# Inverse norms of a spectral attention stage: root and reciprocal on two engines, or one power on GpSimd

## The chip, the cores and the metric

The kernel runs on one core of a Trainium2 chip. A core has TensorE (PE, matmuls), VectorE (DVE), ScalarE (ACT), GpSimd (POOL) and SyncE (SP, which starts the transfers here); they run side by side, each through its own list of instructions in order, and wait for one another by semaphores. The metric is the device time of one execution in microseconds, the median of several.

## The reference

The input is x, 1024 tokens by 256. A first layer works on the layer norm of x; a second one is causal softmax attention and a gated MLP on the layer norm of the result. The change is in the first:

```python
q = (x @ W_q.T).reshape(B, S, H, hd)          # H = 16 heads of hd = 16
kv = (x @ W_kv.T).reshape(B, S, H, hd)
qf, kvf = fft(q), fft(kv)                     # along the head's 16 values
qf = qf / sqrt(sum(abs(qf) ** 2))             # per token and head
kvf = kvf / sqrt(sum(abs(kvf) ** 2))
kvf = cumsum(kvf, axis=1)                     # over the tokens
values = ifft(qf * kvf).real
x = x + values.reshape(B, S, D) @ W_o.T
```

So each token has 32 norms, 16 of q and 16 of kv, and each spectrum is divided by its own.

## The kernel before

The 1024 tokens are NT = 8 tiles of 128 tokens, one token per partition. The Fourier matrices are folded into the weights ahead, so that one matmul (`project_qk`, L631) gives the 512 spectral values of q and kv of a tile. Everything around the change is one loop over n, written out by hand on each engine, in which tile n is at one stage, tile n - 1 at the next, and so on:

- ScalarE squares the spectra of tile n (`square`, L953), and at the start of the turn takes the roots of the sums of tile n - 1 (L996, `norm` from `ss`).
- VectorE does, in this order: `energy(n - 1)` (L1196, sums of the squares, `ss`, 128x32), `norm_u(n - 4)` (L1247, L1248), `multiply(n - 2)` (L1222 to L1229, the complex product of q and the running sum; its last two instructions, L1227 and L1229, work within `region_d`), `unit(n - 1)` (L1202, the reciprocal of `norm`, and L1207, twice, the division of kv and of q), then `norms(n - 3)` (L1240 to L1243, residual and layer-norm statistics).
- TensorE does `project_qk(n + 1)`, `project_o(n - 3)` (L664), `turn_u(n - 4)` (L675), `turn_prod(n - 2)` (L654) and `cumulate(n - 1)` (L639, L645: the running sum over tokens by a triangular matrix). `cumulate` waits for `unit`.
- GpSimd sets two constants for ScalarE, then the rows of ones in `k_stack` (L1110) and `vals` (L1113), then adds each tile's kv to a sum (`add_to_sum`, L1120), and in between scales four halves of the attention's weights (`scale_attn`, L1123). Later it makes the third parts of the projections (L1143).

The loop's last turns already hold the second layer's first projections (`project_part`, L693). Their results are split into three bf16 parts: `first_part` on ScalarE (L982), `rest_of` on VectorE (L1257), `second_part` on ScalarE (L977), the difference on GpSimd (L1143). SyncE stores them to `spread` (L514) and loads them back as `q_stack` and `k_stack` (L504), from which attention's first matmul (L739) reads.

The tiles `ss`, `norm` and `inv_norm` have two buffers each, by the tile's parity.

Of the kernel before, what the change touches and what calls it, by code (L numbers as in the profile page):

```python
# [6 lines left out]
P = 128  # L7
S = 1024
D = 256
H = 16  # L10
# [3 lines left out]
NT = S // P  # L14
# [20 lines left out]
ALU = mybir.AluOpType  # L35
ACT = mybir.ActivationFunctionType
# [232 lines left out]
def seq_preln_kernel(nc, x, xt, wq, wkv, wo_t, ln, fwq_t, fwk_t, fwv, fwo, a, b, win_t, wup_t,  # L269
                     wdown_t, consts, out):  # L270
    with ExitStack() as ctx:
        def sb(name, shape, dt=F32):
            return ctx.enter_context(nc.sbuf_tensor(name, shape, dt))

        def sem(name):
            return ctx.enter_context(nc.semaphore(name))
# [27 lines left out]
        def placed(name, shape, base, offset=0):  # L304
# [26 lines left out]
        f_q = region_e.take(NI, D)  # L331
        f_k = region_e.take(NI, D)
# [14 lines left out]
        ss = sb("ss", [P, 2, 2 * H])  # L347
        norm = sb("norm", [P, 2, 2 * H])
        inv_norm = sb("inv_norm", [P, 2, 2 * H])
# [7 lines left out]
        stds2 = sb("stds2", [P, NT])  # L357
        scales = sb("scales", [P, NT])
        eps = sb("eps", [P, 2])
        std1, scale1, bias1 = sb("std1", [P, NT]), sb("scale1", [P, NT]), sb("bias1", [P, NT])  # L360
        u = region_d.take(2, D)
        base = sb("base", [P, NT, D])
# [81 lines left out]
        centered, sq_ready, kvn_ready, qn_ready, sum_ready = (  # L444
            sem(n) for n in ("centered", "sq_ready", "kvn_ready", "qn_ready", "sum_ready"))
# [6 lines left out]
        ss_ready, norm_ready, var2_ready, std2_ready = (  # L452
            sem(n) for n in ("ss_ready", "norm_ready", "var2_ready", "std2_ready"))
# [10 lines left out]
        pool_steps, eps_set = sem("pool_steps"), sem("eps_set")  # L464
# [469 lines left out]
        def _(act):  # L934
# [44 lines left out]
            def first_part(n):  # L979
                hf, c, w = PROJECTIONS[n]  # L980
                act.wait_ge(pe_proj, n + 1)
                nc.scalar.copy(part[w][hf][:, 0, c * BANK:(c + 1) * BANK], PART_BANKS[n % 4]).then_inc(part1, 1)  # L982
# [8 lines left out]
            nc.scalar.activation(std1[:, 0:1], eps[:, 0:1], ACT.Sqrt)  # L991
            read_weights()
            for n in range(NT + 4):
                if 0 <= n - 1 < NT:
                    act.wait_ge(ss_ready, n)
                    nc.scalar.activation(norm[:, (n - 1) % 2, :], ss[:, (n - 1) % 2, :], ACT.Sqrt)\  # L996
                        .then_inc(norm_ready, 1)
                if 0 <= n - 4 < NT:
                    scale_u(n - 4)
                for part_n in CAST_SOON.get(n, ()):  # L1000
                    first_part(part_n)
                if n < NT:
                    square(n)
                if 0 <= n - 4 < NT:
                    read_ut(n - 4)
                if n == 1:
                    read_output()
                if n == 2:
                    read_m()
                if 0 <= n - 2 < NT:  # L1010
                    read_pt(n - 2)
                for part_n in SPLIT_TURNS.get(n, ()):
                    second_part(part_n)
                if 0 <= n - 3 < NT:
                    act.wait_ge(var2_ready, n - 2)
                    nc.scalar.activation(stds2[:, n - 3:n - 2], mv2[:, n - 3, 1:2], ACT.Sqrt, bias=eps[:, 1:2],
                                         scale=1 + RMS_EPS).then_inc(std2_ready, 1)
                if n == 5:
                    act.wait_ge(pe_wu, 1)
                    act.wait_ge(ld_ln, 16)  # L1020
                    for i in range(NI):
                        nc.scalar.activation(w_u[:, i, 0:D], b8[7][:, i * D:(i + 1) * D], ACT.Copy,
                                             scale=lnw[:, 0, i:i + 1]).then_inc(wu_ready, 1)
                        nc.scalar.activation(w_u[:, i, D:D + R], a_sb[:, i, :], ACT.Copy,
                                             scale=lnw[:, 1, i:i + 1]).then_inc(wu_ready, 1)
                for part_n in CAST_LATE.get(n, ()):
                    first_part(part_n)
                if n == NT + 2:
                    read_values(0)
                    read_values(1)  # L1030
# [73 lines left out]
        @block.gpsimd  # L1104
        def _(pool):
            nc.gpsimd.memset(eps[:, 0:1], LN_EPS).then_inc(eps_set, 1)
            nc.gpsimd.memset(eps[:, 1:2], LN_EPS * RMS_EPS).then_inc(eps_set, 1)
            pool.wait_ge(eps_set, 2)
            pool.wait_ge(centered, 2 * NI)
            nc.gpsimd.memset(k_stack[KROWS:KROWS + MROWS, :, :, :, :].rearrange("p g c j n -> p (g c j n)").bitcast(F32),  # L1110
                             TWO_MINUS_ONES).then_inc(pool_set, 1)
            pool.wait_ge(pool_set, 1)
            nc.gpsimd.memset(vals[:, :, :, R:VW], 1.0).then_inc(pool_set, 1)  # L1113

            def add_to_sum(t):
                pool.wait_ge(kvn_ready, t + 1)
                if t >= 2:
                    pool.wait_ge(sum_ready, t - 1)
                before = kv_sum[:, t, :] if t >= 2 else qkn[:, 0, D:2 * D]
                nc.gpsimd.tensor_tensor(kv_sum[:, t + 1, :], before, qkn[:, t % 2, D:2 * D], ALU.add).then_inc(sum_ready, 1)  # L1120

            def scale_attn(w, i):
                nc.gpsimd.tensor_scalar(w[:, i, :], w[:, i, :], lnw[:, 0, i:i + 1], None, ALU.mult)\  # L1123
                    .then_inc(scaled_attn, 1)

            add_to_sum(1)
            add_to_sum(2)
            pool.wait_ge(ld_ln, 16)
            pool.wait_ge(ld_attn, 32)
            scale_attn(f_q, 0)  # L1130
            add_to_sum(3)
            scale_attn(f_q, 1)
            add_to_sum(4)
            scale_attn(f_k, 0)
            add_to_sum(5)
            scale_attn(f_k, 1)
            add_to_sum(6)
            for n in range(2 * NI * NC):
                hf, c, w = PROJECTIONS[n]
                cols = slice(c * BANK, (c + 1) * BANK)  # L1140
                pool.wait_ge(rest1, n + 1)
                pool.wait_ge(part2, n + 1)
                nc.gpsimd.tensor_tensor(part[w][hf][:, 2, cols], rest[:, n % 2, :], part[w][hf][:, 1, cols],  # L1143
                                        ALU.subtract).then_inc(part3, 1)

            steps = Counted(pool_steps)
            pool.wait_ge(ld_b, 16)
            pool.wait_ge(pool_steps, steps.mark(nc.gpsimd.tensor_copy(b_parts[:, 0, :], b_sb)))
            pool.wait_ge(pool_steps, steps.mark(
                nc.gpsimd.tensor_tensor(b_rest, b_sb, b_parts[:, 0, :], ALU.subtract)))  # L1150
            pool.wait_ge(pool_steps, steps.mark(nc.gpsimd.tensor_copy(b_parts[:, 1, :], b_rest)))
            nc.gpsimd.tensor_tensor(b_parts[:, 2, :], b_rest, b_parts[:, 1, :], ALU.subtract).then_inc(bparts_ready, 2)

            for p in range(SPLITS):
                whole_of, high_of, _, i = halves[p]
                pool.wait_ge(pe_pair, 2 * UNIT_STEPS[FREE_AFTER[p]])
                if p == 2:
                    pool.wait_ge(ld_mlp, 16 * MLP_LOADS)
                if p >= 4:
                    ins = nc.gpsimd.tensor_scalar(high_of[:, i, :], whole_of[:, i, :], lnw[:, 1, i:i + 1], None, ALU.mult)  # L1160
                else:
                    ins = nc.gpsimd.tensor_copy(high_of[:, i, :], whole_of[:, i, :])
                ins.then_inc(whigh_ready, 1)

        @block.vector
        def _(dve):
            done = Counted(dve_done)

            def need(value):
                dve.wait_ge(dve_done, value)  # L1170
# [28 lines left out]

            def unit(t):  # L1200
                dve.wait_ge(norm_ready, t + 1)
                need(done.mark(nc.vector.reciprocal(inv_norm[:, t % 2, :], norm[:, t % 2, :])))  # L1202
                if t >= 2:
                    dve.wait_ge(pe_cum, max(3, 2 * (t - 2) + 1))
                    dve.wait_ge(sum_ready, max(1, t - 2))
                for half, made in ((1, kvn_ready), (0, qn_ready)):
                    nc.vector.tensor_tensor(  # L1207
                        qkn[:, t % 2, half * D:(half + 1) * D].rearrange("p (h s) -> p h s", s=HD),
                        PSUM_QK[t % 3][:, half * D:(half + 1) * D].rearrange("p (h s) -> p h s", s=HD),
                        inv_norm[:, t % 2, half * H:(half + 1) * H].unsqueeze(2).broadcast_to([P, H, HD]),  # L1210
                        ALU.mult).then_inc(made, 1)
# [108 lines left out]
            for kind, number in ORDER:  # L1320
# [7 lines left out]
                of, n = USES[number]  # L1328
# [111 lines left out]
```

## Time and profile before

| | us |
|---|---|
| median of 3 runs | 277.71 |
| lowest, highest | 277.50, 278.36 |
| the profiled execution | 277.24 |
| its span on the core | 275.5 |
| busy: PE, DVE, ACT, POOL | 259.3, 189.0, 140.8, 47.9 |

Times in the rows are microseconds from the start of the span. In a timeline a row of the form "x2" stands for neighbours that are alike; the number behind the start is then from the first one's start to the last one's end. A busy share averages over stages with different limits; the stage of the change is the first 50 us. The times of the profiled execution lie 0.2% under the median.

### The profile page before, as it was taken

What the parts mean: (1) busy time and instruction counts of PE and PEld (TensorE: products, weight loads), DVE (VectorE), ACT (ScalarE), POOL (GpSimd) and SP (SyncE); (2) the same over time, 40 slices, a digit from 0 to 9 for tenths busy, and PEclk for the clock granted to TensorE, in tenths of its full rate; (3) what the DMA queues carried; (4) which work ended last, traced back from release to release, by engine and by line L of the source; (5) the groups of instructions that cost most, each with busy time, mean ns of one, the idle gap of its engine ahead of it and who ended that gap; (6) DMA issues with size and microseconds to landing.
All of it is one profiled execution on the core that took longest, in us unless ns stands there. A gap on an engine that the chain in (4) does not pass through costs nothing.

```text
span 275.5 us, 4743 instructions
## 1 busy us (share of the span) xinstructions
PE 259.3 (94%) x1615; PEld 151.8 (55%) x1615; DVE 189.0 (69%) x639; ACT 140.8 (51%) x249; POOL 47.9 (17%) x38
## 2 busy tenths in 40 slices
PE   3999979979879999999999999999999999999996
PEld 3666756634444443344434432324586777778995
DVE  3069998859969999897879999953575653445111
ACT  2243565634455639648765758687516644334000
POOL 0932430413303500000200269000000000000000
PEclk9999999999999999999999999999999999999999
DMA  6950003697969317800000000000000000000111
GB/s 166 351 191 2 1 0 115 199 342 232 296 198 266 123 40 232 265 5 13 23 3 0 2 3 2 2 2 0 1 2 0 1 2 0 0 0 20 39 43 55
DMA packets 15825, 22.32 MB, mean 81 GB/s; under 512 B 1641, under 2 KB 12873, under 8 KB 15801
## 3 DMA queue, kind: packets, MB, share of 16 engines
q1 hardware_dynamic: 15800, 22.01, 25.7%
q8 instruction: 13, 0.21, 0.3%
q14 instruction: 12, 0.09, 0.1%
HBM read 14.37 MB, written 7.34 MB: 79 GB/s over the span
## 4 chain that ended last, share of the span: by engine, by line
PE 75%; DVE 9%; DMA 5%; ACT 5%; issue 3%; SPq 1%; POOL 1%; DVEq 0%; POOLq 0%; ACTq 0%
PE pv L780 13%; PE pair L870 12%; PE bank L739 12%; PE pair L754 11%; PE bank L916 8%; DMA k_stack<-spread 3%; PE pair L631 3%; PE pair L760 2%; PE pv L870 2%; PE pair L693 2%; ACT region_a L1061 2%; PE pv L693 1%; PE bank L586 1%; PE pair L880 1%; DMA region_a<-in_wq 1%
## 5 line engine op out<-in xcount | busy, mean ns | idle before, releaser
L1267 DVE CUSTOM_DVE_ANT_0 junk<-bank,cst 128x512 bf16<-128x512 f32 (+1 forms) x192 | 95.5, 554 | 13.8 <-PE bank L739 13.2
L1061 ACT ACTIVATE region_a<-pair 128x1024 f32<-128x1024 f32 (+3 forms) x96 | 73.2, 810 | 36.6 <-PE pair L760 26.8
L739 PE MATMUL bank<-k_stack,q_stack 96*128 96x512 bf16 (+1 forms) x192 | 50.2, 330 | 3.0 <-DMA k_stack<-spread 2.6
L754 PE MATMUL pair<-q_stack,k_stack 99*128 99x512 bf16 (+3 forms) x192 | 48.2, 327 | 1.2 <-ACT region_a L1061 0.7
L780 PE MATMUL pv<-region_a,vals 128*32 128x512 f32 (+3 forms) x384 | 41.0, 498 | 0.1
L739 PEld LDWEIGHTS bank<-k_stack,q_stack 96*128 96x128 bf16 x192 | 16.5, 97 | 42.0 <-DVE mpart L1267 30.1
L754 PEld LDWEIGHTS pair<-q_stack,k_stack 99*128 99x128 bf16 x192 | 17.7, 98 | 18.2 <-ACT region_a L1061 8.5
L760 PE MATMUL pair<-later_b,ident_b 128*128 128x128 bf16 x128 | 24.9, 219 | 0.0
L916 PE MATMUL bank<-w_down_hi,hidden 128*128 128x256 f32 x128 | 22.9, 281 | 0.0
L1095 ACT ACTIVATE vals<-pair 128x512 f32<-128x512 f32 x16 | 9.5, 597 | 21.6 <-PE pair L880 21.6
L916 PEld LDWEIGHTS bank<-w_down_hi,hidden 128*128 128x128 f32 x128 | 19.6, 188 | 0.0
L916 PE MATMUL bank<-w_down_lo,hidden 128*128 128x256 f32 x64 | 17.9, 280 | 0.0
L1392 DVE TENSOR_TENSOR vals<-vals,pair 128x512 f32<-128x512 f32 x11 | 7.6, 688 | 13.0 <-ACT vals L1095 13.0
L1267 DVE DVE_READ_ACCUMULATOR2_ANT mpart<- 128x1 f32 x192 | 16.0, 83 | 0.0
L631 PE MATMUL pair<-region_a,x_t 128*128 128x512 f32 x32 | 15.0, 595 | 0.7 <-ACT region_a L938 0.7
L1401 DVE TENSOR_TENSOR region_b<-bank,base 128x256 f32<-128x256 f32 x8 | 3.4, 426 | 17.0 <-PE bank L916 17.0
L780 PEld LDWEIGHTS pv<-region_a,vals 128*32 128x32 f32 x384 | 7.7, 108 | 12.1 <-issue 8.3
L760 PEld LDWEIGHTS pair<-later_b,ident_b 128*128 128x128 bf16 x128 | 12.6, 98 | 2.6
L1143 POOL TENSOR_TENSOR region_c<-rest,region_c 128x512 bf16<-128x512 f32 x8 | 9.2, 1157 | 21.7 <-ACT region_c L977 21.6
L870 PE MATMUL pair<-u_hi,w_in_hi 128*128 128x512 f32 x32 | 12.9, 403 | 0.0
L870 PE MATMUL pair<-u_hi,w_in_lo 128*128 128x512 f32 x32 | 12.7, 397 | 0.0
L870 PE MATMUL pair<-u_lo,w_in_hi 128*128 128x512 f32 x32 | 12.5, 390 | 0.0
(150 smaller groups left out, 407.1 us busy)
## 6 DMA issues: line engine op xcount, KB each, us to landing
spread<-region_c SPq DMA_DIRECT2D x8, 384.0 KB, 2.7
q_stack<-spread SPq DMA_DIRECT2D x8, 384.0 KB, 4.2
k_stack<-spread SPq DMA_DIRECT2D x8, 384.0 KB, 5.0
spread<-region_c SPq DMA_DIRECT2D x8, 256.0 KB, 3.0
x_t<-in_xt SPq DMA_DIRECT2D x2, 512.0 KB, 7.2
region_b<-in_x SPq DMA_DIRECT2D x2, 512.0 KB, 8.4
spread<-region_c SPq DMA_DIRECT2D x8, 128.0 KB, 2.6
region_c<-in_wdown_t SPq DMA_DIRECT2D x2, 512.0 KB, 8.5
```

The source lines that it names most:

```text
L631: last = nc.tensor.matmul(PSUM_QK[t % 3], x_t[:, i, t * P:(t + 1) * P], spec_w[:, i, :], start=(i == 0), stop=(i == NI - 1))
L693: product = nc.tensor.matmul(PART_BANKS[n % 4], weights[:, i, hf * P:(hf + 1) * P], u_t[:, i, c * BANK:(c + 1) * BANK], start=(i == 0), st ...
L739: nc.tensor.matmul(bank[use % RING][:, 0:keys], q_stack[0:KROWS, c, g, j, i % QT * P:(i % QT + 1) * P], k_stack[0:KROWS, g, k, j, 0:keys], ...
L754: last = nc.tensor.matmul(pair[m % 2][:, e, 0:BANK - q0], k_stack[0:KROWS + MROWS, g, b // QT, j, b % QT * P:(b % QT + 1) * P], q_stack[0: ...
L760: last = nc.tensor.matmul(pair[m % 2][:, e, 0:P], ident_b[:, :], later_b[:, :], start=False, stop=True)
L780: last = nc.tensor.matmul(pv[j * VW:(j + 1) * VW, q0:BANK], vals[:, b, g * G + j, :], probs[:, (m + j // 2) % PRING, j % 2, 0:BANK - q0], ...
L870: last = nc.tensor.matmul(out, w[:, i, cols], act[:, i, toks], start=(i == 0 and k == 0), stop=(stop and i == NI - 1 and k == len(passes) ...
L916: last = nc.tensor.matmul(b8[4 + t % 3][:, 0:D], hidden[f][:, part_h, toks], w[:, f, :], start=(f == 0 and k == 0), stop=(f == NF - 1 and ...
L1061: nc.scalar.activation(probs[:, m % PRING, :, 0:columns], pair[m % 2][:, :, 0:columns], ACT.Exp, scale=HD ** -0.5).then_inc(exp_ready, 1)
L1095: nc.scalar.activation(gate[:, n % 4, :], b8[n % 2], ACT.Silu).then_inc(silu_ready, 1)
L1143: nc.gpsimd.tensor_tensor(part[w][hf][:, 2, cols], rest[:, n % 2, :], part[w][hf][:, 1, cols], ALU.subtract).then_inc(part3, 1)
L1267: nc.vector.tensor_tensor_reduce(junk[:, use % RING, 0:keys], bank[use % RING][:, 0:keys], cst[:, mask:mask + keys], 1.0, LOWEST, ALU.add, ...
```

## The change

The sums of squares go to GpSimd, which raises them to the power of minus one half and writes `inv_norm` itself. ScalarE's root and VectorE's reciprocal of it go. The exponent is a tile `minus_half` of 128x32, set by GpSimd at its start. `norm_ready`, on which VectorE's `unit` waits, now comes from GpSimd.

```diff
+        minus_half = sb("minus_half", [P, 2 * H])
...
@@ scalar
             for n in range(NT + 4):
-                if 0 <= n - 1 < NT:
-                    act.wait_ge(ss_ready, n)
-                    nc.scalar.activation(norm[:, (n - 1) % 2, :], ss[:, (n - 1) % 2, :], ACT.Sqrt)\
-                        .then_inc(norm_ready, 1)
...
@@ gpsimd
-            pool.wait_ge(eps_set, 2)
+            nc.gpsimd.memset(minus_half[:, :], -0.5).then_inc(eps_set, 1)
+            pool.wait_ge(eps_set, 3)
...
+            def inverse_norm(t):
+                pool.wait_ge(ss_ready, t + 1)
+                if t >= 2:
+                    pool.wait_ge(qn_ready, t - 1)
+                nc.gpsimd.tensor_tensor(inv_norm[:, t % 2, :], ss[:, t % 2, :], minus_half[:, :], ALU.pow)\
+                    .then_inc(norm_ready, 1)
...
+            inverse_norm(0)
+            inverse_norm(1)
             add_to_sum(1)
+            inverse_norm(2)
             add_to_sum(2)
             pool.wait_ge(ld_ln, 16)
             pool.wait_ge(ld_attn, 32)
-            scale_attn(f_q, 0)
-            add_to_sum(3)
...
+            for t, (w, i) in enumerate(((f_q, 0), (f_q, 1), (f_k, 0), (f_k, 1)), start=3):
+                inverse_norm(t)
+                scale_attn(w, i)
+                add_to_sum(t)
+            inverse_norm(NT - 1)
...
@@ vector
             def unit(t):
                 dve.wait_ge(norm_ready, t + 1)
-                need(done.mark(nc.vector.reciprocal(inv_norm[:, t % 2, :], norm[:, t % 2, :])))
```

GpSimd's list behind its first constants, before (`region_b` holds the sum of kv, `region_a` the divided spectra, `region_e` the attention's weights; ISA is the pair of MODIFY_POOL_CONFIG of the profile):

```order
L1110 MEMSET k_stack 3x8192
L1113 MEMSET vals 128x128x16
L1120 ISA
L1120 TENSOR_TENSOR region_b<-region_a 128x256
L1120 TENSOR_TENSOR region_b<-region_b,region_a 128x256
L1123 TENSOR_SCALAR region_e<-region_e,lnw 128x256
```

and in the changed kernel, where the lines are 2 lower at the sets:

```order
L1108 MEMSET k_stack 3x8192
L1111 MEMSET vals 128x128x16
L1117 ISA
L1117 TENSOR_TENSOR inv_norm<-ss,minus_half 128x32 x2
L1125 TENSOR_TENSOR region_b<-region_a 128x256
L1117 TENSOR_TENSOR inv_norm<-ss,minus_half 128x32
L1125 TENSOR_TENSOR region_b<-region_b,region_a 128x256
L1117 TENSOR_TENSOR inv_norm<-ss,minus_half 128x32
L1128 TENSOR_SCALAR region_e<-region_e,lnw 128x256
```

The powers of tiles 0 and 1 stand behind both sets and the ISA, and each later one ahead of the sum of its own tile.

VectorE's list, the turn n = 4, before:

```order
L1196 TENSOR_REDUCE ss<-region_a 128x32
L1247 RECIPROCAL scales<-stds 128x1
L1248 TENSOR_SCALAR bias<-mv,scales 128x1
L1222 TENSOR_TENSOR region_d<-region_a,pair 128x256
L1224 TENSOR_TENSOR region_d<-region_a,pair 128x128 x2
L1227 TENSOR_TENSOR region_d<-region_d 128x16x7
L1229 TENSOR_TENSOR region_d<-region_d 128x16x7
L1202 RECIPROCAL inv_norm<-norm 128x32
L1207 TENSOR_TENSOR region_a<-pair,inv_norm 128x256 x2
L1240 TENSOR_TENSOR base<-region_b,bank 128x256
```

and in the changed kernel (`energy` is L1202, `multiply` L1227 to L1234, `unit` L1212, `norms` L1245):

```order
L1202 TENSOR_REDUCE ss<-region_a 128x32
L1252 RECIPROCAL scales<-stds 128x1
L1253 TENSOR_SCALAR bias<-mv,scales 128x1
L1227 TENSOR_TENSOR region_d<-region_a,pair 128x256
L1229 TENSOR_TENSOR region_d<-region_a,pair 128x128 x2
L1232 TENSOR_TENSOR region_d<-region_d 128x16x7
L1234 TENSOR_TENSOR region_d<-region_d 128x16x7
L1212 TENSOR_TENSOR region_a<-pair,inv_norm 128x256 x2
L1245 TENSOR_TENSOR base<-region_b,bank 128x256
```

One instruction is gone and the rest stand as they stood; between the sums and the division of the same tile there are now six instructions and GpSimd's power.

## Rows read from the trace of the kernel before

**Rows 1.** The page: TensorE's and the others' busy time; tenths in 40 slices.

```profile
PE 259.3 (94%) x1615; PEld 151.8 (55%) x1615; DVE 189.0 (69%) x639; ACT 140.8 (51%) x249; POOL 47.9 (17%) x38
...
PE   3999979979879999999999999999999999999996
...
DVE  3069998859969999897879999953575653445111
...
PEclk9999999999999999999999999999999999999999
```

**Rows 2.** The chain that ended last, in order: start, us, what.

```profile
16.69 0.43 PE pair L639 x2
...
24.40 0.47 DVE m_block L1188 x2
...
40.55 0.70 PE pair L639 x2
...
46.88 0.53 ACT region_c L977
...
56.86 0.49 PE bank L739 x3
```

**Rows 3.** Timeline of VectorE: start, us, engine, line, operation, out<-in, count, idle before.

```profile
14.43 0.76 DVE L1207 TENSOR_TENSOR region_a<-pair,inv_norm 128x256 f32<-128x256 f32 x2
...
24.80 0.68 DVE L1196 TENSOR_REDUCE ss<-region_a 128x32 f32<-128x512 f32 x1
...
26.43 0.27 DVE L1227 TENSOR_TENSOR region_d<-region_d 128x112 f32<-128x112 f32 x1
...
26.93 0.34 DVE L1202 RECIPROCAL inv_norm<-norm 128x32 f32<-128x32 f32 x1
27.31 0.76 DVE L1207 TENSOR_TENSOR region_a<-pair,inv_norm 128x256 f32<-128x256 f32 x2
27.98 0.41 DVE L1240 TENSOR_TENSOR base<-region_b,bank 128x256 f32<-128x256 f32 x1
...
28.98 0.65 DVE L1196 TENSOR_REDUCE ss<-region_a 128x32 f32<-128x512 f32 x1
...
32.14 0.41 DVE L1240 TENSOR_TENSOR base<-region_b,bank 128x256 f32<-128x256 f32 x1
...
44.57 0.76 DVE L1207 TENSOR_TENSOR region_a<-pair,inv_norm 128x256 f32<-128x256 f32 x2
45.25 0.68 DVE L1257 TENSOR_TENSOR rest<-pv,region_c 128x512 f32<-128x512 f32 x1
```

**Rows 4.** Timeline of TensorE, 10 to 37 us.

```profile
28.18 0.60 PE L639 MATMUL pair<-region_a,cst 128*128 128x256 f32 x2
...
30.76 1.03 PE L664 MATMUL bank<-region_a,region_d 128*128 128x256 f32 x4
...
32.06 0.60 PE L639 MATMUL pair<-region_a,cst 128*128 128x256 f32 x2
...
36.38 0.70 PE L639 MATMUL pair<-region_a,cst 128*128 128x256 f32 x2 [0.28 <-DVE region_a L1207]
```

**Rows 5.** Timeline of ScalarE: the root of one tile.

```profile
25.51 0.23 ACT L996 ACTIVATE norm<-ss 128x32 f32<-128x32 f32 x1 [0.69 <-DVE ss L1196]
```

**Rows 6.** GpSimd: its timeline, line L1120 alone, and groups by line.

```profile
13.89 1.81 POOL L1113 MEMSET vals<- 128x2048 f32 x1
19.27 0.73 POOL L1120 TENSOR_TENSOR region_b<-region_a 128x256 f32<-128x256 f32 x1 [3.57 <-DVE region_a L1207]
...
L1120 POOLq MODIFY_POOL_CONFIG  x2: 21/21/21, 15.6 to 15.7; - x2
L1120 POOL TENSOR_TENSOR region_b<-region_a x1: 731/731/731, 19.3 to 19.3; 128x256 f32<-128x256 f32 x1
...
L1143 POOL TENSOR_TENSOR region_c<-rest,region_c 128x512 bf16<-128x512 f32 x4 | 4.6, 1156 | 10.9 <-ACT region_c L977 10.9
L1123 POOL TENSOR_SCALAR region_e<-region_e,lnw 128x256 f32<-128x256 f32 x4 | 3.7, 927 | 0.0
```

**Rows 7.** L1227 beside GpSimd: timeline of VectorE, and the chain.

```profile
49.20 0.75 DVE L1227 TENSOR_TENSOR region_d<-region_d 128x112 f32<-128x112 f32 x1
...
48.66 1.17 POOL region_c L1143
```

## What I predict, and how

> **What bounds the kernel now.** I read four things in this order. First the busy shares and the slices: TensorE is busy for 94% of the span at its upper clock level, and in the slices of the first 50 us VectorE stands beside it at nines and eights while GpSimd is mostly idle [rows 1]. So there are two candidates for the bound of the stage that the change touches, the normalisation of tiles 0 to 7. Then the chain of waits: from before 24.4 until 40.5 us it runs through VectorE alone, one turn of the loop after the other, and every turn holds one reciprocal of inverse norms; it then passes through TensorE to the first parts of the keys and queries, GpSimd's subtractions, a store and a load of the stacks, and lets attention begin at 56.86 [rows 2]. Whatever shifts that point shifts the 219 us behind it, in which the chain is matmuls and their readers, so I carry a shift at 56.86 to the end one for one.
>
> Third, one turn of VectorE [rows 3], the one with tile 3 as n - 1: the row sums (`energy`) at 24.80, `norm_u`, `multiply` of the tile before until 26.93, the reciprocal at 26.93, the two products of `unit` at 27.31, `norms` at 27.98, and the next `energy` at 28.98. The turn is 4.18 us. Fourth, TensorE's rows: its work is unbroken from 10.41 to 36.1; it first waits for VectorE at 36.38, for 0.28 us [rows 4]. Its own turn, from 28.18 to 32.06, is 3.88 us. So in this stage VectorE leads the chain but TensorE is only 0.3 us behind it per turn.
>
> **What goes.** Per tile a root on ScalarE of 0.23 us [rows 5]. ScalarE is idle around it and on no piece of the chain there, so I cost it at nothing. And per tile a reciprocal on VectorE: from its start at 26.93 to the product at 27.31, 0.38 us [rows 3]. Eight of them are 3.0 us of VectorE, but not 3.0 us of time. Up to tile 4 TensorE's unbroken work would take over: `norms` of tile 2, which starts at 32.14, can't start before TensorE ends its product at about 31.6 [rows 4], so VectorE gets 0.50 us ahead there and no more. Tiles 5 and 6 add 0.38 each, since there TensorE waits. The most that removal can bring is 0.50 + 0.76 = 1.26 us at 40.5, and so 1.2 us in all, 0.4%.
>
> **What comes.** A power on GpSimd for 32 columns, p us long, eight times; a set of `minus_half` (128x32) at the kernel's start, where GpSimd waits for the first weights anyway. No row of the trace shows a power. Below, it is no cheaper than a sum of its shape. GpSimd's sum of 256 columns takes 0.731 us and its difference of 512 columns 1.156 [rows 6]: (1.156 - 0.731) / 256 = 1.66 ns a column and 0.30 us fixed, so 0.30 + 32 x 0.00166 = 0.35 us. Above, I count arithmetic: a power is a logarithm, a product and an exponential, each with a split of the number, a polynomial, and the special cases, some 60 steps as I estimate, up to 120 if digits are carried in pairs. If each step costs what a column of a sum costs (0.053 us per 32 columns), p is 0.30 + 60 x 0.053 = 3.5 us, and 6.7 us with 120 steps. If the steps stay in registers they cost less than a sum, which also reads and writes, and p could be near 1.5. I take 3.5: the row it is made of is the only elementwise rate that GpSimd shows, and a bare sum's time would mean that 60 steps cost nothing. The range keeps 0.35 and 6.7.
>
> The Trainium skill ("GPSIMD Engine Reference", section 7) gives 4 cycles for each step of a dependent chain in fp32 unless the code is unrolled. At the 1.2 GHz of that page's companion ("Advanced Engine Details and Errata", Clock Domains) 60 such steps are 0.2 us a column, an estimate of 6.7 us for 32 columns; no row here shows such a chain.
>
> **The first power starts late.** GpSimd sets `k_stack` and `vals` until 15.70 [rows 6], while the old way had tile 0's products start at 14.43 [rows 3]. Behind the sets stands a pair of MODIFY_POOL_CONFIG at 15.6 and 15.7 [rows 6], and the changed order keeps them ahead of the first power. What they cost is hidden in before: the first sum starts at 19.27, 0.07 us after its operand, so the cost L is between 0 and 3.5 us. I take the middle, 1.7, and keep both ends. Tile 0's power then runs from 17.4 to 20.9, and its products start at 21.0 instead of 14.43. Before, TensorE took them up at 16.69 [rows 2].
>
> The Trainium skill ("GPSIMD Engine Reference", section 2.1) gives about 6 us from MODIFY_POOL_CONFIG to the first use of freshly loaded code. The trace speaks against that size here, as 3.57 us after 15.70 a sum already runs; by 6 us the sum below would be 4.3 us larger.
>
> **The new turn.** In it the power stands in series: `energy` of a tile comes after `unit` of the tile before, the power after `energy`, `unit` after the power. What ran beside it, `norm_u` and `multiply`, is 1.45 us (25.48 to 26.93) [rows 3]. And the last two instructions of `multiply` may not run beside GpSimd: the row of L1227 at 49.20 took 0.75 us and not 0.27, and ended at 49.95, just behind GpSimd's subtraction of 48.66 to 49.83 [rows 7]. They alone of the turn's larger instructions have two operands in SBUF. So with p over about 1.0 they stand behind the power with 0.5 us (26.43 to 26.93). The turn is then: hand-over 0.06, p, L1227 and L1229 0.5, two products 0.71, `norms` 1.0, `energy` 0.6 = p + 2.9. It passes the old 4.18 us at p = 1.3. With 3.5 it is 6.4 us, 2.2 us more than before.
>
> This reading of L1227 agrees with the Trainium skill ("SBUF — State Buffer", on the shared port pair), where a VectorE instruction with two inputs in SBUF and a GpSimd instruction that reads SBUF shut each other out for a whole instruction; without it the turn would be 0.5 us shorter and the sum below some 3.5 us smaller.
>
> **The sum.** Tile 0's products start at 21.0. The next two turns have no `norms`: 5.4 us each (the turn less 1.0), so 31.7 for tile 2. Five turns of 6.4 follow, one of them longer by 0.4 (`spread_m`, at 24.40 in rows 2): 21.0 + 10.7 + 31.9 + 0.4 = 64.0 for tile 7, against 44.57 before [rows 3]. That is 19.4 us. Behind tile 7 come the rests, the second parts and GpSimd's subtractions. Before, the second parts had waited for ScalarE's reads of TensorE until 46.88 though the first rest was done at 45.9 [rows 2, 3]; this slack of 0.9 is absorbed. So +18.5 us at the store, and at 56.86. The other queues are no later: the eighth power ends at 63.5, before GpSimd's first subtraction at 66; the fourth scaling of weights (0.93 us each [rows 6]) follows the power of tile 6 and ends at 58.4, before TensorE's first projection at 59. `add_to_sum` waits as before for the products of its own tile. The span of 275.5 becomes 294.0, and the profiled execution's 277.24, 295.7. Against the median of 277.71 I predict **296.2 us**.
>
> **The rivals.** (a) Faster: p under 0.85 and L near 0. Tile 0 then reaches TensorE at 15.70 + p + 0.06 + 0.44 + 0.06, later than 16.69 by p - 0.43, and TensorE, unbroken until 36, passes that on. With p = 0.36 the gain is the full 1.2 us: 276.5. It is gone at p of 1.2, since from 1.0 on the turn lengthens too; against it speaks that the root alone takes ScalarE 0.23 us with a table, and GpSimd would need its power at the price of a sum. (b) No change: p from 0.85 to 1.3 with L near 0, or a still shorter p with L up to 1.5; VectorE's saving pays for the late start: 277 to 278.5. (c) The code's load decides: p small but L at 3.5. With p of 0.35 the products of tile 0 start at 19.6, TensorE has them at 20.1 and not at 16.69, 3.4 late, and 1.2 come back: 279.9; with p of 1.2, 281.2. Nothing in the profile says where between 0 and 3.5 it lies. (d) The power is long, p of 6.7: the turn is 9.6 us, 5.4 more than before; 3.2 us times 8 beyond my forecast: 322. For it speaks the count of steps if they follow on each other; against it only that a library for whole vectors should overlap them. That the change doesn't do what it says would be a reciprocal or root that stays; the order shows both gone.
>
> **Chances.** Faster (a) 0.07. No change (b) 0.08. Short power with a costly load, or p up to 2 (c and its like, 279 to 285) 0.22. My forecast, p of 2 to 5 (285 to 309) 0.38. The long power (d), 309 to 324, 0.20, and beyond it 0.05. The range reaches from the lower end of (c) to the upper end of (d): 279 to 324, which leaves 0.15 to 0.2 out. A measurement of this kernel tells 0.3%, 0.8 us, from no change. So faster 0.07, same 0.08, slower 0.85.
>
> **What would show it.** The powers' own rows give p: 3.5 if I am right; under 1 and everything else falls too. The gap between the end of the set of `vals` and the first power is L. The start-to-start time of `unit` should be p + 2.9, with L1227 (L1232 in the changed file) at its end behind the power in each turn. The chain between 16 and 64 us should alternate between GpSimd and VectorE, TensorE should show gaps of 2 us and more per turn, and the start of attention should stand near 75.4. If it doesn't move by what `unit` of tile 7 moved, less 0.9, the link to the end is wrong. If TensorE's clock falls in these gaps, its rows of this stage get longer, which my sum leaves out as they are off the chain.

## The result and the profile after

The changed kernel takes 307.39 us (median; 307.21 to 307.49) against 277.90 us for the kernel before in the same comparison: a ratio of 1.1052, 95% interval 1.1029 to 1.1075, and in a second comparison 1.1055 (1.1016 to 1.1093). It is slower by 29.5 us. I had forecast slower by 18.5, 296.2 us, in a range of 279 to 324.

The page of the changed kernel: busy time by engine, tenths in 40 slices of 7.6 us, and the chain that ended last, by line.

```profile
PE 271.8 (89%) x1615; PEld 157.9 (52%) x1615; DVE 186.5 (61%) x631; ACT 139.2 (46%) x241; POOL 91.4 (30%) x47
...
PE   4947859459979689999999999999999999999996
...
DVE  2023444444759959998988799999256546355211
...
POOL 1989788997413305200002010950000000000000
PEclk9997887976999999999999999999999999999999
...
PE 63%; POOL 16%; issue 6%; DVE 5%; DMA 4%; ACT 4%; SPq 1%; POOLq 0%; DVEq 0%; ACTq 0%
```

Against [rows 1], GpSimd has nines where it stood idle, VectorE has twos to fours where it had nines, and TensorE's slices have holes, all within the first 11 slices. Behind them the two pages read alike. GpSimd is now 16% of the chain.

The powers themselves, as the line of `inverse_norm` gives them in the changed kernel (operation, count, ns min/median/max, first and last start):

```profile
L1117 POOL TENSOR_TENSOR inv_norm<-ss,minus_half x8: 5437/5452/5457, 15.5 to 69.6; 128x32 f32<-128x32 f32 x8
L1117 POOLq MODIFY_POOL_CONFIG  x2: 10/10/10, 15.4 to 15.4; - x2
...
  DVE region_a L1212: 35.2, 8
```

One power takes 5.45 us, and VectorE's `unit` waited 35.2 us for the eight. One turn of VectorE, the one of [rows 3], now looks like this:

```profile
36.83 0.68 DVE L1202 TENSOR_REDUCE ss<-region_a 128x32 f32<-128x512 f32 x1
...
38.46 0.27 DVE L1232 TENSOR_TENSOR region_d<-region_d 128x112 f32<-128x112 f32 x1
38.77 0.28 DVE L1234 TENSOR_TENSOR region_d<-region_d 128x112 f32<-128x112 f32 x1
43.20 0.76 DVE L1212 TENSOR_TENSOR region_a<-pair,inv_norm 128x256 f32<-128x256 f32 x2 [4.16 <-POOL inv_norm L1117]
43.88 0.41 DVE L1245 TENSOR_TENSOR base<-region_b,bank 128x256 f32<-128x256 f32 x1
...
44.88 0.65 DVE L1202 TENSOR_REDUCE ss<-region_a 128x32 f32<-128x512 f32 x1
```

The sums are ready at 37.5, `norm_u` and `multiply` are over at 39.0, and then VectorE stands for 4.16 us. The next turn is the same, from 43.20 to 51.10: 7.90 us where it was 4.16 to 4.5. So the turn is a ring: `energy` of a tile, its power, its `unit`, `norms`, and `energy` of the next tile. The chain of the changed kernel shows the ring in the first turns, and further on the link to attention:

```profile
13.61 1.76 POOL vals L1111
...
15.46 5.47 POOL inv_norm L1117
20.93 0.02 issue
20.95 0.76 DVE region_a L1212 x2
21.71 0.60 DVE ss L1202
22.31 0.07 issue
22.38 5.44 POOL inv_norm L1117
...
78.71 1.17 POOL region_c L1149
...
86.89 0.49 PE bank L740 x3
```

Between these rows, from 37.73 to 67.14, the chain goes from one power to the next along GpSimd's own list (scaling, sum, then some 0.8 us of "issue"). GpSimd's timeline says what it waited for in that time, the sums of VectorE, so the ring holds there too:

```profile
45.61 5.45 POOL L1117 TENSOR_TENSOR inv_norm<-ss,minus_half 128x32 f32<-128x32 f32 x1 [0.83 <-DVE ss L1202]
```

`unit` starts for tile 0 at 20.95 and for tile 7 at 75.07, against 14.43 and 44.57 [rows 3]: 6.5 and 30.5 us later. GpSimd's second subtraction is 30.05 us later (78.71 against 48.66 [rows 7]), attention's first matmul 30.03 (86.89 against 56.86 [rows 2]), the span's end 30.2. So the whole loss arises between 15 and 75 us, and nothing behind gives any of it back.

### The profile page after: what moved, and what is told of

It reads as the page before. It is cut to its first block, busy times and chain, and to the rows that moved or that the text cites. A ratio compares the mean times of both kernels' runs of the same rounds, so it can differ in the third digit from the quotient of the medians.

```text
span 305.7 us, 4742 instructions
## 1 busy us (share of the span) xinstructions
PE 271.8 (89%) x1615; PEld 157.9 (52%) x1615; DVE 186.5 (61%) x631; ACT 139.2 (46%) x241; POOL 91.4 (30%) x47
## 4 chain that ended last, share of the span: by engine, by line
PE 63%; POOL 16%; issue 6%; DVE 5%; DMA 4%; ACT 4%; SPq 1%; POOLq 0%; DVEq 0%; ACTq 0%
PE pv L781 11%; PE pair L871 11%; PE bank L740 11%; POOL inv_norm L1117 11%; PE pair L755 10%; PE bank L917 7%; DMA k_stack<-spread 3%; POOL k_stack L1108 2%; PE pair L761 2%; PE pv L871 2%; PE pair L694 2%; PE pv L694 2%; ACT region_a L1058 2%; PE pair L881 1%; POOL region_b L1125 1%
## 5 line engine op out<-in xcount | busy, mean ns | idle before, releaser
L1117 POOL TENSOR_TENSOR inv_norm<-ss,minus_half 128x32 f32<-128x32 f32 x8 | 43.6, 5448 | 7.1 <-DVE ss L1202 7.0
L1212 DVE TENSOR_TENSOR region_a<-pair,inv_norm 128x256 f32<-128x256 f32 x16 | 6.0, 420 | 35.2 <-POOL inv_norm L1117 35.2
L640 PE MATMUL pair<-region_a,cst 128*128 128x256 f32 x16 | 6.9, 518 | 19.3 <-DVE region_a L1212 19.3
L632 PE MATMUL pair<-region_a,x_t 128*128 128x512 f32 x32 | 19.7, 753 | 0.7 <-ACT region_a L939 0.7
L640 PEld LDWEIGHTS pair<-region_a,cst 128*128 128x128 f32 x16 | 2.8, 220 | 21.6 <-DVE region_a L1212 21.6
```

Source lines behind the costliest of these rows:

```text
L632: last = nc.tensor.matmul(PSUM_QK[t % 3], x_t[:, i, t * P:(t + 1) * P], spec_w[:, i, :], start=(i == 0), stop=(i == NI - 1))
L640: nc.tensor.matmul(PSUM_C[:, 0:D], tri, qkn[:, t % 2, D:2 * D], start=True, stop=(t == 0)).then_inc(pe_cum, 1)
L1117: nc.gpsimd.tensor_tensor(inv_norm[:, t % 2, :], ss[:, t % 2, :], minus_half[:, :], ALU.pow)\
```

## The experiments

Ratios are against the kernel before in the same comparison. The first two questions were what a power costs, and whether that alone is the loss.

**The power by itself.** A small kernel without any of the computation:

```diff
+        alone = [(32, ALU.add)] + [(cols, ALU.pow) for cols in (1, 8, 16, 32, 64, 128, 256)] + [
+            (cols, ALU.add) for cols in (1, 32, 256)]
+        beside = [(32, ALU.pow, 40), (512, ALU.add, 24), (64, ALU.pow, 72)]
...
+                nc.gpsimd.tensor_tensor(res[:, 0:cols], a[:, 0:cols], half[:, 0:cols], kind).then_inc(steps, 1)
...
+                for r in range(count):
+                    ins = nc.vector.tensor_tensor(one_c[:, n, :], one_a[:, :], one_b[:, :], ALU.subtract)
```

> A kernel of its own, which leaves the whole computation out and writes zeros: powers and sums on GpSimd alone, at 1 to 256 columns, one with other bases (squares of x), then three of them (power of 32, sum of 512, power of 64) while VectorE runs a row of differences of 128x112 with two operands in SBUF. Theory: the power's price is per column, (5.45 - 0.30) / 32 = 0.16 us, over a fixed 0.3, so 8 columns 1.6 us, 64 columns 10.6, 256 columns 41.5, whatever the bases. Rival: a price per call with few columns in it, so 8 columns cost nearly what 32 do. VectorE beside the power: theory of a lock that is held while operands are read only, one difference is late by a few tenths at the power's start, all others take 0.27 us; rival, the one of my prediction, a lock for the whole instruction: one difference takes 5 us. Beside the sum of 512 columns both expect one difference of some 0.7 us or more.

Its groups by shape (count, then busy us and mean ns; powers and sums of one shape are in one group):

```profile
L47 POOL TENSOR_TENSOR res<-base,half 128x128 f32<-128x128 f32 x1 | 20.8, 20779 | 0.1
...
L47 POOL TENSOR_TENSOR res<-spread_in,half 128x32 f32<-128x32 f32 x1 | 5.4, 5435 | 0.1
...
L47 POOL TENSOR_TENSOR res<-base,half 128x16 f32<-128x16 f32 x1 | 2.9, 2899 | 0.1
L47 POOL TENSOR_TENSOR res<-base,half 128x8 f32<-128x8 f32 x1 | 1.7, 1653 | 0.1
```

From 8 to 128 columns the power grows by (20.779 - 1.653) / 120 = 0.159 us a column over a fixed 0.38; the other set of bases tried (`spread_in`) costs the same 5.43. The price is per column, as expected, and 96 times a sum's 1.66 ns. The rows beside VectorE brought what neither theory had expected:

```profile
92.63 7.50 DVE L74 TENSOR_TENSOR one_c<-one_a,one_b 128x112 f32<-128x112 f32 x40 [88.54 <-POOL res L47]
...
93.98 11.45 POOL L47 TENSOR_TENSOR res<-base,half 128x32 f32<-128x32 f32 x1 [1.38 <-DVE one_c L74]
```

VectorE was not late at all; the power was. VectorE's row of differences ends at 100.13, and the power, begun at 93.98 by the profile, ends at 105.43, 5.3 us behind that, about as long as it takes alone: it stood still until the row was over. The sum of 512 columns and the power of 64 beside the other two rows did the same (4.31 and 22.50 us, ending 1.1 and 10.4 us behind their rows). So an unbroken row of differences with two operands in SBUF keeps GpSimd's work from getting on at all. A second small kernel put a set between the differences:

```diff
+                    ins = nc.vector.tensor_tensor(one_c[:, n, :], one_a[:, :], one_b[:, :], ALU.subtract)
...
+                    nc.vector.memset(gap[:, n, :], 0.0)
```

> A kernel of its own that leaves the whole computation out and writes zeros. VectorE alternates a difference of 128x112 with two operands in SBUF with a set of 128x200, 24 times, and GpSimd starts a power of 32 columns, then a sum of 512, beside such a row. Theory (the power reads its operands in its first tenths of a microsecond and holds nothing while it computes): the power takes 5.4 to 5.8 us and at most one difference is late, by less than 0.5; beside the sum of 512, which reads all along, one difference is late by up to 1 us, or the sum waits for a set and takes a little longer. Rival (a lock for the whole instruction): a difference waits 5 us for the power, or the power waits for the row's end.

```profile
13.88 5.48 POOL L49 TENSOR_TENSOR res<-base,half 128x32 f32<-128x32 f32 x1 [0.80 <-DVE one_c L76]
22.13 1.31 POOL L49 TENSOR_TENSOR res<-base,half 128x512 f32<-128x512 f32 x1 [2.77 <-DVE one_c L76]
```

and of VectorE, two of its differences:

```profile
16.27 0.21 DVE L76 TENSOR_TENSOR one_c<-one_a,one_b 128x112 f32<-128x112 f32 x1
...
22.46 1.11 DVE L76 TENSOR_TENSOR one_c<-one_a,one_b 128x112 f32<-128x112 f32 x1
```

In the midst of the power a difference takes its 0.21 us, as do all beside it, and the power its 5.48. Beside the sum of 512 one difference waits until the sum is done, 1.11 us. So the two exclude each other while operands stream, and a power of 32 columns does not stream for most of its time. That it takes its operands in at its start is my inference; the rows show only that VectorE passes.

**Everything but the power.** The same instruction in the same place as a product:

```diff
-                nc.gpsimd.tensor_tensor(inv_norm[:, t % 2, :], ss[:, t % 2, :], minus_half[:, :], ALU.pow)\
+                nc.gpsimd.tensor_tensor(inv_norm[:, t % 2, :], ss[:, t % 2, :], minus_half[:, :], ALU.mult)\
```

> The changed kernel with a product in place of the power, so the inverse norms are wrong numbers, and everything else, waits, order, operands, is the same. Theory (the power's own time is all of the loss, and behind it stands the gain that TensorE's unbroken work caps): 0.35 us per product, 276.5 us, 1.2 under the kernel before. Rival (the way through GpSimd costs hand-overs, or its place behind the sets, that eat the gain): 277.7 or more.

276.91 us, ratio 0.9947 (0.9926 to 0.9967): 1.5 us faster than before, with 1.2 within the interval. The product takes 0.25 us. The first row of TensorE's timeline behind the start of `project_qk` at 10.63 that has any wait is this one:

```profile
38.77 0.44 PE L676 MATMUL bank<-cst,region_d 128*128 128x128 f32 x2 [0.71 <-ACT region_d L966]
```

Where it had waited for VectorE at 36.38 [rows 4], it no longer does. This is the cap: with 0.38 us per turn taken off VectorE, TensorE's unbroken work bounds the stage. The order, the hand-overs and the place behind the sets cost nothing that the gain does not cover; the power's duration is the whole loss.

**Half the columns.**

```diff
-                nc.gpsimd.tensor_tensor(inv_norm[:, t % 2, :], ss[:, t % 2, :], minus_half[:, :], ALU.pow)\
+                nc.gpsimd.tensor_tensor(inv_norm[:, t % 2, 0:H], ss[:, t % 2, 0:H], minus_half[:, 0:H], ALU.mult)
+                nc.gpsimd.tensor_tensor(inv_norm[:, t % 2, H:2 * H], ss[:, t % 2, H:2 * H], minus_half[:, H:2 * H],
+                                        ALU.pow)\
```

> The changed kernel with the power on 16 of the 32 columns (kv's) and a product on the other 16 (q's, wrong numbers). Theory (price per column, turn = power + 2.4 us): the power is 2.7 us, with the product 3.1 in all, 2.35 shorter eight times: 288.6 us. Rival (a price per call): the power stays near 5.4, 307 to 310. Rival (the turn does not follow the power one for one): between.

289.99 us, ratio 1.0425 (1.0399 to 1.0451), expected 288.6. The two together take 3.1 us, and the turn is 5.55:

```profile
42.60 2.93 POOL L1118 TENSOR_TENSOR inv_norm<-ss,minus_half 128x16 f32<-128x16 f32 x1
...
48.15 2.93 POOL L1118 TENSOR_TENSOR inv_norm<-ss,minus_half 128x16 f32<-128x16 f32 x1
```

With 5.45 us the turn was 7.90, with 3.1 it is 5.55: the turn is the power and 2.45 us. The time follows it too: 2.35 us less per tile, eight tiles, 18.8, and 17.4 measured between the medians. The rest went behind tile 7: from its `unit` to GpSimd's second subtraction it is 4.7 us here (56.66 to 61.39) and was 3.6 (75.07 to 78.71), as the chain now passes there through TensorE, whose first projection behind tile 6 took 3.35 us.

**One tile.** Tiles 1 to 7 go back to root and reciprocal:

```diff
             for n in range(NT + 4):
+                if 1 <= n - 1 < NT:
+                    act.wait_ge(ss_ready, n)
+                    nc.scalar.activation(norm[:, (n - 1) % 2, :], ss[:, (n - 1) % 2, :], ACT.Sqrt)\
+                        .then_inc(norm_ready, 1)
...
-            inverse_norm(1)
...
-            inverse_norm(2)
...
-                inverse_norm(t)
...
-            inverse_norm(NT - 1)
...
+                if t >= 1:
+                    need(done.mark(nc.vector.reciprocal(inv_norm[:, t % 2, :], norm[:, t % 2, :])))
```

> Only tile 0 takes GpSimd's power; tiles 1 to 7 have the root on ScalarE and the reciprocal on VectorE as before. Theory (a serial power in each turn, the start counted once): tile 0's products at 20.95, TensorE's cumulate of tile 0 at 21.4 and not 16.69, 4.7 late, less 0.3 of idle at 36.38: 282.1 us, and 25 us of the loss belong to the other seven. Rival (the late start is most of the loss, the turns overlap with it): 290 or more.

284.25 us, ratio 1.0225 (1.0198 to 1.0252), 6.3 us and not 4.4. The rest, 23 us, belongs to the other seven tiles, 3.3 each; in the profiles the seven turns from `unit` of tile 0 to that of tile 7 grew from 30.1 to 54.1 us, 3.4 each. But 1.9 us were unexplained. The chain of this kernel shows them:

```profile
20.98 0.43 DVE region_a L1214
21.42 0.04 issue
21.46 0.90 PE pair L640 x2
22.36 3.21 PE pair L632 x4
25.58 0.80 PE pv L610 x8
...
26.64 0.43 PE pair L640 x2
...
27.51 1.72 PE pair L632 x4
```

`cumulate` starts at 21.46, as worked out, but it and `project_qk` take 0.90 and 3.21 us; at full clock, a turn later, they take 0.43 and 1.72, so 1.96 more. The stretches say why (PE, PEld, DVE, ACT, POOL busy, then the granted clock):

```profile
16.00:21.00 5.00, 0.81 (x2) 0.00 (x0) 0.02 (x1) 0.00 (x0) 4.95 (x1) 1.00 0.31 114
21.00:26.00 5.00, 4.54 (x13) 2.51 (x13) 4.22 (x12) 0.71 (x2) 0.72 (x1) 0.66 0.00 0
26.00:31.00 5.00, 5.00 (x24) 3.69 (x24) 3.14 (x10) 1.54 (x5) 1.35 (x2) 1.00 0.00 0
```

TensorE stood still for 4.65 us, and the work behind that ran in part at the lower level, 1.2 GHz: a mean of 0.66 over 5 us. The test is to fill the gap:

```diff
+                if n == 1:
+                    for k in range(5):
+                        nc.tensor.matmul(b8[7], ident, cst[:, C_IDFT:C_IDFT + BANK], start=True, stop=True)
                 if 0 <= n - 1 < NT:
                     cumulate(n - 1)
```

> The kernel in which tile 0 alone takes the power, with five matmuls of no use (128x512, fp32, 4.3 us) ahead of TensorE's first cumulate, in its gap of 4.65 us. Theory (the 1.9 us by which that kernel was slower than worked out are the low clock of 0.66 behind the gap, on the chain): 1.9 us less, ratio 1.0155 in place of 1.0225. Rival (something else of the late start): no change, or 1.024 if the useless matmuls run into the next work.

> The kernel in which tile 0 alone takes the power, once more, as the partner of the one with useless matmuls: ratio 1.0225 by both theories.

With it 283.09 us, ratio 1.0163 (1.0138 to 1.0188), without it 285.24 us and 1.0246 (1.0219 to 1.0273) in the same comparison: 2.2 us less, and the matmuls of the stage have their full-clock times:

```profile
21.87 0.70 PE L640 MATMUL pair<-region_a,cst 128*128 128x256 f32 x2
22.40 1.88 PE L632 MATMUL pair<-region_a,x_t 128*128 128x512 f32 x4
```

**The clock in the changed kernel.** There the projections behind tile 6 are hit. TensorE's timeline of the changed kernel has the first at 69.52, and the chain gives it 3.41 us, where in the kernel before the same four matmuls took 1.72 (at 41.68):

```profile
69.52 3.62 PE L694 MATMUL pv<-u_t,region_e 128*128 128x512 f32 x4
```

The edit puts four useless matmuls ahead of `cumulate` in the turns n = 6 and 7:

```diff
+                if n in (6, 7):
+                    pe.wait_ge(wu_ready, 2 * NI)
+                    for k in range(4):
+                        nc.tensor.matmul(b8[7], ident, cst[:, C_IDFT:C_IDFT + BANK], start=True, stop=True)
```

> The changed kernel with four matmuls of no use (128x512, fp32) ahead of cumulate in each of two turns, in the gap in which TensorE waits for the power, so that its clock may not fall before the projections. Theory (the low clock between 60 and 77 us costs only what the path through tile 7's products leaves free, 0.3 to 0.5): 307.0. Rival (the low clock, at which the projections' 1.72 us became 3.41, is a part of the loss): 3 us less, 304.5.

307.43 us, ratio 1.105 (1.1002 to 1.1098): no change that can be told, though the projections are back at full clock:

```profile
68.96 1.88 PE L694 MATMUL pv<-u_t,region_e 128*128 128x512 f32 x4
```

From `unit` of tile 7 to GpSimd's second subtraction it is 3.27 us (75.41 to 78.68) in place of 3.64. But that can't be put down to the useless matmuls: the changed kernel itself, profiled once more, has the same 3.26 without them. There the two projections took 3.26 and 1.88 us in the timeline (3.62 and 2.24 in the first profile), and the chain goes through tile 7's products:

```profile
75.72 0.76 DVE region_a L1212 x2
...
78.98 1.16 POOL region_c L1149
```

So in the changed kernel the low clock costs 0.4 us in one profiled execution and nothing in the other: most of it lies beside the eighth power. A fall of the clock costs 2 us where TensorE is the bound and next to nothing where it waits for the next power anyway.

**Taking `norms` out of the ring.** `energy` of the next tile moves ahead of it:

```diff
+            energy(0)
             for n in range(NT + 4):
-                if 0 <= n - 1 < NT:
-                    energy(n - 1)
...
                 if 0 <= n - 1 < NT:
                     unit(n - 1)
+                if 0 < n < NT:
+                    energy(n)
```

> The changed kernel with VectorE's energy of the next tile moved ahead of norms, right behind unit, so that norms runs beside the power and not ahead of it. Theory (energy, power, unit and norms are one closed ring): norms, 1.0 us, leaves the ring in five turns, spread_m (0.5) in one; GpSimd's own list (scaling and sum, 1.6 us) then begins to bound and gives 0.8 instead of 1.0 in three of them: 4.9 us less, 302.5. Rival (GpSimd's list is already the bound): no change, 307.4.

302.33 us, ratio 1.085 (1.080 to 1.090), expected 302.5. The powers now follow GpSimd's own sum without a wait, every 7.03 us:

```profile
43.14 0.73 POOL L1125 TENSOR_TENSOR region_b<-region_b,region_a 128x256 f32<-128x256 f32 x1
43.82 5.46 POOL L1117 TENSOR_TENSOR inv_norm<-ss,minus_half 128x32 f32<-128x32 f32 x1
...
50.85 5.45 POOL L1117 TENSOR_TENSOR inv_norm<-ss,minus_half 128x32 f32<-128x32 f32 x1
```

GpSimd is full in these turns, and the kernel is still 8.5% slower than before. No order of the other engines can mend that, as the sum shows: eight powers are 43.6 us, and eight old turns of 3.9 to 4.2 us are some 32.

**The late start.** The set of `vals` moves from ahead of the first power into GpSimd's wait behind the second sum:

```diff
-            nc.gpsimd.memset(vals[:, :, :, R:VW], 1.0).then_inc(pool_set, 1)
...
             add_to_sum(2)
+            nc.gpsimd.memset(vals[:, :, :, R:VW], 1.0).then_inc(pool_set, 1)
```

> The changed kernel with the set of vals (1.81 us) moved from ahead of the first power to behind the second sum, where GpSimd idles 1.75 us. Theory: the first power starts at 14.1 in place of 15.46 and the whole ring with it: 306.0 us. Rival (the first use of power code waits for something hidden behind the set): the first power starts no earlier or takes longer, 307.4.

306.57 us, ratio 1.0998 (1.0952 to 1.1043). That is 1.5 us under the changed kernel by the ratios, about as expected, but the intervals overlap, so the runs don't settle it. The rival is out: the first power starts as soon as its sums are there.

**A version that might beat both.** The kernel before with ScalarE's `Abs_reciprocal_sqrt`, which needs neither power nor reciprocal, for the inverse norms and the layer norms' scales:

```diff
-                    nc.scalar.activation(norm[:, (n - 1) % 2, :], ss[:, (n - 1) % 2, :], ACT.Sqrt)\
+                    if n >= 3:
+                        act.wait_ge(qn_ready, n - 2)
+                    nc.scalar.activation(inv_norm[:, (n - 1) % 2, :], ss[:, (n - 1) % 2, :], ACT.Abs_reciprocal_sqrt)\
...
-                need(done.mark(nc.vector.reciprocal(inv_norm[:, t % 2, :], norm[:, t % 2, :])))
...
-                need(done.mark(nc.vector.reciprocal(scales[:, t:t + 1], stds2[:, t:t + 1])))
```

> The kernel before with ScalarE's Abs_reciprocal_sqrt in place of the root and of VectorE's reciprocal, for the inverse norms and for the layer norms' scales; no power. Theory (VectorE leads in the stage but TensorE is close behind it): per turn 0.38 + 0.19 us of VectorE go, of which TensorE's unbroken work leaves 1.2 to 1.6 us in all: 276.2. Rival (VectorE's time in the stage is the bound by itself): 8 x 0.57 = 4.5 us less, 273.2. Rival (another table for each function): slower. Whether its accuracy will do is open.

277.93 us, ratio 0.9984 (0.9953 to 1.0015): not to be told from before. The 4.5 us of the rival are out, and the 276.2 expected is not shown either. Within the stage the gain shows: from TensorE's first `project_qk` to attention's first matmul it is 45.1 us (11.98 to 57.12), where before it was 46.45 (10.41 to 56.86). But this profiled execution began that work 1.6 us later than the one of before, as this start lies between 10.4 and 12.0 in the runs here, and the medians don't separate 1.3 us from it. In `norms` VectorE now waits for TensorE in two turns, 0.60 us each, where before it did in one, for 0.21 us (at 23.38):

```profile
24.95 0.42 DVE L1241 TENSOR_TENSOR base<-region_b,bank 128x256 f32<-128x256 f32 x1 [0.60 <-PE bank L664]
...
33.39 0.42 DVE L1241 TENSOR_TENSOR base<-region_b,bank 128x256 f32<-128x256 f32 x1 [0.60 <-PE bank L664]
```

Half as much again taken off VectorE (0.57 us a turn in place of 0.38) gives hardly more than the product in the power's place did, whose same stretch is 45.4 us (10.63 to 56.01): the cap again.

## Why the prediction came out as it did

- **What bounds the stage, and the cap of the gain: right.** I worked out 1.2 us as the most that the removal can bring; the product in the power's place gave 1.5 (0.9 to 2.1), and TensorE's rows showed it as the bound.
- **The power in series in the turn: right in kind.** The ring `energy`, power, `unit`, `norms` sets the turn, and its length follows the power one for one at 5.45 and 3.1 us; with `norms` taken out it shrinks until GpSimd's own list bounds it. TensorE's waits for `unit`, forecast at 2 us and more per turn, were 0.8 to 4.3 us, and its clock fell in several of them.
- **The price of the power: this is the step that failed, "0.30 + 60 x 0.053 = 3.5 us".** It measured 5.45. I had taken 60 arithmetic steps at the rate of a sum's column; it costs 96 times that rate. Eight times 1.95 us is 15.6 us too little.
- **The cost of MODIFY_POOL_CONFIG: "I take the middle, 1.7". It was nothing:** the first power starts 0.06 us behind the pair, and the small kernel's first sum 0.1 us behind it. That is 1.7 us too much; the sets ended 0.3 us earlier besides (15.37, not 15.70). The Trainium skill's 6 us ("GPSIMD Engine Reference", section 2.1) appears in no run here.
- **L1227 and L1229 behind the power: wrong.** They ran beside it in 0.27 us each, so the turn is the power and 2.45 us. The terms of the prediction add up to the power and 2.87: 7 x 0.42 = 2.9 us too much (the other terms were 0.08 a turn too small). The row on which I built this was one of a streaming subtraction, and the small kernel shows that such a lock is real for a sum and absent for a power. The Trainium skill's rule on the shared port pair ("SBUF — State Buffer") agrees with the 1.11 us beside the sum and not with the 0.21 beside the power.
- **The slack of 0.9 behind tile 7: half right.** In the first profile only 0.45 was absorbed, as the chain went through TensorE's projections at the low clock, which the prediction had put off the chain; in the second profile of the same kernel 0.8 was. The two casts of one turn, 0.25 us, I had left out, and `spread_m` cost 0.55 and not 0.4.
- The sum with these put right: 18.5 + 15.6 - 1.7 - 0.3 - 2.9 + 0.45 + 0.25 + 0.15 = 30.05 us, and 30.05 is what the two profiles show at the second subtraction; the medians differ by 29.5. The misses partly hid one another: the price alone would have put the time 15.6 us higher than forecast, beyond the 11 that it missed by. And it was luck that tile 0's `unit`, forecast for 21.0, came at 20.95: 3.5 + 1.7 happens to be near 5.45.
- **The link to the end: right.** +30.05 at the subtraction, +30.0 at attention, +30.2 at the end.
- The range held, at the cost of its width of 45 us; the long power, which had a chance of 0.20 at 6.7 us and 322, was 15 us off, the forecast 11.

## What to carry to other kernels

An instruction that moves to an idle engine is judged by its duration in the ring in which it stands, not by that engine's free time: GpSimd had 80% to give, and the turn still grew from 4.2 to 7.9 us. Before such a move, measure the one operation in a kernel of a few lines at two sizes; here that would have given 0.16 us a column and the answer. And ask first what the removal could bring at best: here 1.2 us of 278, since the next engine was 0.3 us behind the leading one.

## What the runs showed of the hardware

- A GpSimd power in fp32 costs 0.38 us and 0.159 us a column of 128 partitions (8 to 128 columns), the same for both sets of bases tried; a product of the same 32 columns costs 0.25 us.
- An unbroken row of VectorE differences with two operands in SBUF made a GpSimd power of 32 columns 11.45 us long, which takes 5.43 alone; with a set between the differences it took 5.48. Beside a sum of 512 columns one such difference waited for its end (1.11 us and not 0.21); beside a power none did.
- After 4.65 us in which TensorE stood still its next work ran at a mean granted clock of 0.66, and 2.15 us of matmuls (at full clock) took 4.11. Useless matmuls in the gap brought 2.2 us where TensorE was the bound and nothing measurable where it was not.
